# First attention of a fused transformer block: products of probabilities and values issued two key steps at a time, with three probability slots

## What was changed

The product of a key step no longer follows the scores of the next one. At every even step s from 2 on, after its scores, TensorE issues the products of s-2 and s-1 back to back; odd steps have no product. The last step's product of a chunk is issued in step 0 of the next chunk, after its scores, and ScalarE's copy of the finished sum moves there too, behind the exponentials of step 0. As the probabilities are needed for longer, `prob` has three slots instead of two, counted over all chunks, and ScalarE waits for the product of three steps ago instead of two. The third slot lies where the weights `w_qk` of the second attention were loaded; these are now loaded in the expert stage that follows, and the place of `x_row_of` is exchanged with theirs.

```diff
--- before.py
+++ after.py
@@ -512,7 +512,10 @@
         nsp = sb("nsp", [P, 2, G0, 3], BF16)
 
         O = XH[:, 0:QA]
-        prob = rows_all[:, 0:2 * G0 * WIDEST].rearrange("p (s h n) -> p s h n", s=2, h=G0)
+        slot = G0 * WIDEST
+        third = later["w_qk"].rearrange("p a b c -> p (a b c)")[:, 0:slot]
+        prob = [view.rearrange("p (h n) -> p h n", h=G0) for view in (rows_all[:, 0:slot], rows_all[:, slot:2 * slot], third)]
+        early = {k: view for k, view in later.items() if k != "w_qk"}
         pb = ctx.enter_context(nc.psum_tensor("t_ps", [P, 8, 512], F32))
         FW, QTURN, QPROJ, KEY, BW, VAL = (0, 1), 2, 3, (4, 6), 5, 7
 
@@ -677,9 +680,9 @@
 
                 sp.wait_ge(fw_done, n_ck)
                 parts_gone(sp)
-                for k, view in later.items():
+                for k, view in early.items():
                     sp.dma_start(view, io[k]).then_inc(later_in, 16)
-                sp.wait_ge(later_in, 16 * len(later))
+                sp.wait_ge(later_in, 16 * len(early))
                 rows_gone(sp, NS - 1)
                 for done in k_stacked + q_stacked:
                     sp.wait_ge(done, SPREAD)
@@ -836,7 +839,7 @@
                         pe.wait_ge(set_up, 3)
                         wait(pe, o_read, c)
                     for h in range(G0):
-                        last = pe.matmul(pb[32 * h:32 * h + D0 + 1, 4, 0:w], values[0:m, s, h, :], prob[0:m, s % 2, h, 0:w],
+                        last = pe.matmul(pb[32 * h:32 * h + D0 + 1, 4, 0:w], values[0:m, s, h, :], prob[(c * NT + s) % 3][0:m, h, 0:w],
                                          start=(s == 0), stop=(s == NT - 1), tile_position=(0, 32 * h))
                     last.then_inc(pv_done, 1)
 
@@ -858,7 +861,7 @@
                 def sums(c):
                     _, _, col, w = CH_[c]
                     if c == 0:
-                        pe.wait_ge(later_in, 16 * len(later))
+                        pe.wait_ge(later_in, 16 * len(early))
                     pe.wait_ge(o_read, c + 1)
                     pe.wait_ge(mu_free, len(ITEMS) + c - RING + 1)
                     pe.matmul(pb[:, 5 + (len(ITEMS) + c) % RING, 0:w], later["wp"][:, C:C + P], O[:, col:col + w],
@@ -870,6 +873,7 @@
                     pe.wait_ge(mu_free, needed[c])
                     if c == PACKED:
                         pe.wait_ge(qrest_ready, n_qg)
+                        pe.wait_ge(p_full, 2 * c * NT)
                     for s in range(NT):
                         end = upto[c * NT + s]
                         for g, step in LATE.items():
@@ -880,12 +884,15 @@
                         for pair in range(2):
                             scores(c, s, pair)
                             items_to(min(n + 1, end))
-                        if s:
+                        if s == 0 and c:
+                            product(c - 1, NT - 1)
+                        elif s and s % 2 == 0:
+                            product(c, s - 2)
                             product(c, s - 1)
                         items_to(end)
                         if c == nchunk - 1 and s % 2 == 0 and s // 2 < c:
                             sums(s // 2)
-                    product(c, NT - 1)
+                product(nchunk - 1, NT - 1)
                 sums(nchunk - 1)
 
             @block.vector
@@ -1111,8 +1118,16 @@
                         if i == step + 2:
                             q_second_part(g)
 
+                def attended(c):
+                    _, _, col, w = CH_[c]
+                    act.wait_ge(pv_done, (c + 1) * NT)
+                    if c == PACKED:
+                        parts_gone(act)
+                    act.activation(O[:, col:col + w], pb[:, 4, 0:w], ACT.Copy).then_inc(o_read, 1)
+
                 rows_gone(act, NS - 1)
                 act.wait_ge(bw_done, n_ck)
+                keys_gone(act, NS - 1)
                 for c in range(nchunk):
                     _, _, col, w = CH_[c]
                     for s in range(NT):
@@ -1125,16 +1140,15 @@
                                 q_first_part(q)
                             if g == step + 3:
                                 q_second_part(q)
-                        wait(act, pv_done, g - 1)
+                        wait(act, pv_done, g - 2)
                         for pair in range(2):
                             act.wait_ge(s_full, g * 2 + pair + 1)
                             scored = pb[0:m, pair, :].rearrange("p (h n) -> p h n", h=2) if c < PACKED else pb[0:m, 2 * pair:2 * pair + 2, :]
-                            act.activation(prob[0:m, s % 2, 2 * pair:2 * pair + 2, 0:w], scored[:, :, 0:w],
+                            act.activation(prob[g % 3][0:m, 2 * pair:2 * pair + 2, 0:w], scored[:, :, 0:w],
                                            ACT.Exp).then_inc(p_full, 1)
-                    act.wait_ge(pv_done, (c + 1) * NT)
-                    if c == PACKED:
-                        parts_gone(act)
-                    act.activation(O[:, col:col + w], pb[:, 4, 0:w], ACT.Copy).then_inc(o_read, 1)
+                        if s == 0 and c:
+                            attended(c - 1)
+                attended(nchunk - 1)
 
 
 def phase_f(nc, io, O, G, x_tm, ident, eps, later, rest_of_l1, l1_loads):
@@ -2040,7 +2054,7 @@
         bd3, iota8 = ctx.enter_context(nc.sbuf_tensor("bd3", [3, E1 * C], BF16)), keep("iota8", [P, RT, E1])
         rest_of_l1 = ((xqkv[C:P, :], 1.0), (wv[C:P], 0.0), (ones[:], 1.0), (nmx_all[:], 0.0), (es_all[:], 1.0), (diag_all[:], 0.0))
         wvT, w0, bd = keep("wvT", [C, 3, H1, C + 1]), keep("w0", [C, H1, C]), keep("bd", [1, E1 * C])
-        l1_loads = ((wvT, "wv1T"), (w0, "w0"), (bd, "bd"), (b0, "b0"), (bg, "bg"), (iota8, "iota8"))
+        l1_loads = ((later["w_qk"], "w_qk"), (wvT, "wv1T"), (w0, "w0"), (bd, "bd"), (b0, "b0"), (bg, "bg"), (iota8, "iota8"))
         phase_f(nc, io, XH[:, 0:QA], rows_G[:, :, 0, :], x_tm, ident, eps, later, rest_of_l1, l1_loads)
         phase_c(nc, io, x_tm, xqkv, nmx_all, es_all, diag_all, ident, ones, wv, wvT, w0, bd, bd3, later)
         phase_d(nc, io, xqkv, rows_G[:, R0:R0 + RT, 0, :], nmx_all, es_all, diag_all, ident, eps, wv, b0, bg, bd3, iota8, later, out)
@@ -2049,7 +2063,7 @@
 
 
 LATER = (("wp", P, C + P), ("rw1", P, 32), ("rw2", 33, E0), ("ew1", P, 3, P), ("ew2", P, 3, P), ("eb2", P, 3),
-         ("ew3", P, 3, P), ("eb3", 1, 3 * P), ("iota", P, FT, E0), ("x_row_of", P, XT), ("w_qk", P, H1, 3, P),
+         ("ew3", P, 3, P), ("eb3", 1, 3 * P), ("iota", P, FT, E0), ("w_qk", P, H1, 3, P), ("x_row_of", P, XT),
          ("w1", P, 2, P), ("wg", P, 2, E1), ("wd", P, 2, E1 * C))
 
 INDICES = ("row_of", "k_row_of", "v_row_of", "x_row_of")
```

## What the kernel has to compute

```python
def _L0_attn_ref(x, W_qkv, b_qkv, W_proj, b_proj):      # x: 4 x 3168 x 64, 4 heads of 16
    qkv = jnp.einsum('bnc,oc->bno', x, W_qkv) + b_qkv
    ...
    attn = jnp.einsum('bhnd,bhmd->bhnm', q, k) * SCALE
    attn = jax.nn.softmax(attn, axis=-1)
    out = jnp.einsum('bhnm,bhmd->bhnd', attn, v)
    out = out.transpose(0, 2, 1, 3).reshape(B, N, C)
    return jnp.einsum('bnc,oc->bno', out, W_proj) + b_proj
...
    h = _L0_tok_ref(x, ...)
    h = jnp.concatenate([h, txt], axis=1)
    h = h + _L0_attn_ref(_layernorm(h, axis=-1), ...)
    h = h + _L0_ffn_ref(_layernorm(h, axis=-1), ...)
    h = h + _L1_attn_ref(_layernorm(h, axis=-1), ...)
    h = h + _L1_ffn_ref(_layernorm(h, axis=-1), ...)
```

## Baseline

| what | value |
|---|---|
| time, median of 3 | 1562.71 us (1562.49 to 1565.75) |
| profiled execution: time, span | 1569.24 us, 1567.7 us (core 7, the slowest) |
| spans of the cores | 1523.9 to 1533.0 us (cores 0 to 3), 1552.6 to 1567.7 us (cores 4 to 7) |
| TensorE busy, whole span | 1393.0 us (89%) |
| VectorE busy, whole span | 1191.5 us (76%) |
| ScalarE busy, whole span | 978.6 us (62%) |
| maxima, L1008 | 721 of 629 ns, 421.1 us |
| exponentials, L1132 | 550 of 655 ns; a pair of the 832-wide ones 1.62 us |
| products with the values, L839 | 2200 of 421 ns, first at 321.3, last at 854.0 us |
| waits of TensorE for L1132 in 460 to 780 us | 1.2 us |
| waits of L1132 for the scores in 460 to 780 us | 96.6 us |

### Profiler output for the unedited kernel

The page is one execution under the profiler, slowest core; times in us unless marked ns, Lnnn a source line. Parts: engine busy times, 40 slices in busy tenths (PEclk is TensorE's granted clock), DMA queues, the critical chain, the costliest instruction groups (busy, mean ns, idle before and its releaser), DMA issues. The chain is left out here.

```text
span 1567.7 us, 33069 instructions; the slowest of 8 cores (1523.9 to 1567.7 us)
## 1 busy us (share of the span) xinstructions
PE 1393.0 (89%) x9919; PEld 832.1 (53%) x9919; DVE 1191.5 (76%) x2220; ACT 978.6 (62%) x1983; POOL 435.9 (28%) x456
## 2 busy tenths in 40 slices
PE   7999977488989999999998898269999999999948
PEld 5777755034434433333333444258888888886512
DVE  5777756579989998887756455169988999999844
ACT  2555555046656666777765344039999999999630
POOL 6787611700010000000000332523433443441112
PEclk9999998569999999999999799579999999999969
DMA  6000029963330000000000000000000000000000
GB/s 85 10 3 2 2 68 189 168 118 50 98 86 2 2 2 1 2 1 2 2 2 1 16 7 13 20 2 1 1 1 1 1 1 1 1 1 1 0 1 11
DMA packets 42467, 38.27 MB, mean 24 GB/s; under 512 B 32786, under 2 KB 37779, under 8 KB 42164
## 3 DMA queue, kind: packets, MB, share of 16 engines
q1 hardware_dynamic: 39722, 29.26, 9.7%
q0 software_dynamic: 2288, 6.44, 1.9%
q10 hardware_dynamic: 288, 0.46, 0.1%
HBM read 22.92 MB, written 13.22 MB: 23 GB/s over the span
## 5 line engine op out<-in xcount | busy, mean ns | idle before, releaser
L1008 DVE TENSOR_REDUCE t_mx<-t_ps 128x1 f32<-128x454 f32 (+1 forms) x721 | 421.1, 629 | 86.6 <-PE t_ps L808 66.5
L1132 ACT ACTIVATE rows<-t_ps 128x832 f32<-128x832 f32 (+7 forms) x550 | 335.2, 655 | 157.1 <-PE t_ps L827 148.3
L1616 DVE TENSOR_REDUCE nmx_all<-c_ps 128x1 f32<-128x912 f32 (+3 forms) x416 | 379.8, 974 | 31.6 <-PE c_ps L1535 30.2
L1704 ACT ACTIVATE c_ps<-c_ps,nmx_all 128x912 f32<-128x912 f32 (+3 forms) x416 | 372.4, 901 | 34.4 <-DVE nmx_all L1616 33.0
L1535 PE MATMUL c_ps<-c_stackq,c_stackk 128*128 128x456 f32 (+2 forms) x1456 | 361.3, 388 | 11.3 <-DVE c_stackk L1609 7.1
L1535 PEld LDWEIGHTS c_ps<-c_stackq,c_stackk 128*128 128x128 f32 (+1 forms) x1456 | 254.4, 189 | 83.9 <-issue 61.3
L808 PE MATMUL t_ps<-Ks,Qs 96*128 96x454 bf16 (+1 forms) x700 | 252.8, 374 | 37.1 <-DVE t_mx L1008 20.6
L827 PE MATMUL t_ps<-Qs,Ks 99*128 99x416 bf16 (+7 forms) x1100 | 230.3, 293 | 9.4 <-ACT rows L1132 6.0
L839 PE MATMUL t_ps<-rows,V 128*17 128x416 f32 (+6 forms) x2200 | 192.9, 421 | 0.6 <-ACT rows L1132 0.3
L808 PEld LDWEIGHTS t_ps<-Ks,Qs 96*128 96x128 bf16 x700 | 65.6, 98 | 174.3 <-issue 158.1
L827 PEld LDWEIGHTS t_ps<-Qs,Ks 99*128 99x128 bf16 (+1 forms) x1100 | 98.6, 101 | 111.1 <-issue 65.7
(11 more groups left out here) (247 smaller groups left out, 1665.4 us busy)
## 6 DMA issues: line engine op xcount, KB each, us to landing
Ks<-k_parts SPq DMA_DIRECT2D x18, 396.0 KB, 23.2
k_parts<-XH SPq DMA_DIRECT2D x9, 288.0 KB
h_rows<-rows SPq DMA_DIRECT2D x2, 896.0 KB
v_rows<-V SPq DMA_DIRECT2D x2, 850.0 KB, 40.3
h_rows<-rows SPq DMA_DIRECT2D x2, 768.0 KB
XH<-in_w_qk SPq DMA_DIRECT2D x1, 1536.0 KB
Qs<-q_parts SPq DMA_DIRECT2D x6, 208.0 KB, 7.4
XH<-in_x SPq DMA_DIRECT2D x3, 351.0 KB, 6.3
```

Source lines behind the costliest of these rows:

```text
L1008: dve.tensor_reduce(mx[:, t % 2, h, k:k + 1], pb[:, 5 + n % RING, 0:min(KU, N - k * KU)], AX.X, ALU.max, negate=True).then_inc(mu_free, 1)
L1132: act.activation(prob[0:m, s % 2, 2 * pair:2 * pair + 2, 0:w], scored[:, :, 0:w], ACT.Exp).then_inc(p_full, 1)
L1616: dve.tensor_reduce(nmx_all[0:w, G, n:n + 1], block_of(w, n % UT), AX.XY if len(places(n % UT)) == 2 else AX.X, ALU.max, negate=True).then ...
L1704: act.activation(scores, scores, ACT.Exp, bias=nmx_all[0:w, G, n:n + 1], accum_out=es_all[0:w, G, n:n + 1]).then_inc(exp_done, 1)
```

## Measured

The edit cost 2.1% of the run time.

The kernel got slower: 1593.04 us (median of 4 runs, 1589.56 to 1606.64) against 1562.6 us (1560.76 to 1565.75), a ratio of 1.0209 with a 95% interval of 1.0147 to 1.027. The profiled execution took 1593.41 us, with a span of 1591.9 us on core 1, the slowest.

What follows compares the result with a forecast made beforehand. TensorE was taken to set the pace where the change acts. Gains of 2 us up to 580 us, 10 us to 780 us and 5.5 us after, less 3.5 us of ScalarE waits, gave 14 us: 1548.5 us, range 1538 to 1561 us.

Steps and rivals of the forecast that it cites:

- the size of the saving on TensorE: Switches around products on TensorE: 0.23 us saved per group, 132 groups fewer over 11 chunks, at most 30 us.
- the waits for ScalarE: Odd steps, shorter for TensorE than ScalarE's 1.62 us pair of exponentials: new waits eat 3 to 4 us of gain.
- a gain of 5.5 us from 780 us on: From 780 us on, some 24 pairs of steps save 5.5 us.
- VectorE's stretch: Up to 580 us, where VectorE is nearly full: only 2 us of the saving counted on.
- The way to the other side: Two-product burst empties VectorE's ring of three banks: 0.2 us for some 60 pairs, 12 us, 1567 us; slower 0.09.
- the moved load and the slots: Later load of w_qk, beside the expert stage: costs nothing; the slots got no term of their own.

## Afterwards

### Why the prediction was wrong

The forecast was a gain of 14 us, to 1548.5 us. It became a loss of 30 us, to 1593.04 us.

**The main cause.** TensorE works off its matmuls in the order of the program, and two products of probabilities and values back to back (a burst) hold up everything behind them for 1.52 us at 416 columns: the scores for ScalarE's exponentials, and the items, whose maxima VectorE takes. In that time ScalarE and VectorE finish what they have and run dry: the exponentials have scores for one step ahead at most, the maxima a ring of three banks. Their lost time is then made up in series with TensorE, not beside it. With the pairing alone undone, and all the rest of the change kept, the kernel took 1565.04 us against 1565.82 us for the one before on the same chip (ratio 0.9982, interval 0.9943 to 1.002): the pairing is the whole loss.

**Right: the size of the saving on TensorE.** The prediction put the fixed cost of a separate group of products at 0.14 us behind it and 0.09 us ahead of it, 0.23 us in all. With exponentials and maxima both cut to half their length, so that neither held TensorE up at 416 columns, a pair of steps at 416 columns took 4.40 us instead of 4.62 us, and a 416-wide chunk 2.1 to 3.0 us less than the unpaired kernel with the same halving; twelve pairs at 0.23 us are 2.8 us. The Trainium skill, "TensorEngine Tiling (Array Packing)", Key Properties, says that a change of the tiling mode drains TensorE. These products stand in four column groups and their neighbours use the whole width, and a fixed cost of 0.23 us agrees with that, though no run here tells a drain from another fixed cost.

**Wrong: the waits for ScalarE.** The prediction gave them 3 to 4 us in all. It had seen that an odd step, without products, is shorter for TensorE than the 1.62 us of its two exponentials, and took this as a small remainder. It did not follow one pair of steps around its loop: burst 1.52, two items 0.40, scores until ScalarE starts 0.61, two exponentials 1.62, 0.14 to the scores that need the bank they free, those scores and an item 0.64. That is 4.93 us, where the forecast counted on 4.62 - 0.23 = 4.39 us and a little. With the pairing undone two steps took 4.62 us again. The miss is 0.54 us for each pair, by which three such chunks of twelve pairs would be 19 us off; they were 16 us off (7.9 us longer, where 8.3 us less, 36 pairs at 0.23 us, stood in the sum before the waits). The 416-wide chunks grew from 58.3, 58.4 and 55.4 us to 60.5, 61.5 and 58.0 us. With the exponentials halved the third fell to 51.9 us; before the change the same halving left it at 54.8 us, 0.6 us less than whole. ScalarE had spare time before the pairing, and has none of use after it. The last chunk, without items, grew from 40.1 to 44.2 us, where the ring plays no part: there TensorE waited for an exponential 12 times, 7.6 us in all, instead of once for 0.4 us. ScalarE was already on the path of that chunk before the change (40.1 us, and 35.1 us with the exponentials halved), where the forecast counted on a gain of 5.5 us from 780 us on; the last two chunks together lost 7.9 us.

**Wrong: VectorE's stretch.** The prediction counted on 2 us of gain in the stretch up to 580 us, as VectorE had 3 us of idle time in 120. Instead the chunks 2 to 6, which ended at about 602 us in the kernel before, lost 11.5 us. The 3 us of idle time were the room for a gain and also the margin against a loss. After the change VectorE's waits for items from 460 to 780 us are 49.0 us instead of 31.6 us, and the chunk of 384 columns, where it had been nearly full, grew most: 69.4 us instead of 63.5 us. With only the maxima halved it took 61.2 us, with only the exponentials halved 69.5 us, so there it is the ring. VectorE held this chunk up somewhat before the change too: with both halved and no pairs it took 60.3 us instead of 63.5 us. Items that wait for a bank also hold up the scores behind them, so ScalarE idles as well: in the trace of that chunk three items waited 0.18 us each in a row, and scores whose exponential had ended at about 574.94 us started at 576.24 us. The Trainium skill, "TensorE: Matmul & The Clock Gate", Step-by-step: what each phase is for, says that matmuls stay in program order and only weight loads are pulled ahead; those scores, ready and 1.3 us late behind items, agree with it.

**The way to the other side was named, and too small.** The burst that empties the ring was there, priced at 0.2 us for some 60 pairs, with a time of 1567 us. Its terms do not give that time: the forecast of 1548.5 us already held the waits for ScalarE, so 12 us more are 1560.5 us, or 1562.5 us without the 2 us of gain up to 580 us. The price of 0.2 us was near the truth at 272 columns, where halving the maxima gave back 2.0 and 2.2 us for twelve pairs, but the 384-wide chunk lost 5.9 us, 0.5 us a pair. And the ring was not alone. In truth both side engines ran dry: halving the exponentials alone gave 1575.16 us, halving the maxima alone 1573.66 us, and both together 1532.84 us. From 1593.04 us the first two save 18 and 19 us, and the two together 60 us, more than the sum: where one wait is gone, the other holds the chunk. The kernel before with both halved took 1544.53 us, so 18 of the 60 us are what this halving gives without pairs. These are single executions on more than one chip, but the profiles agree: between the first and the last copy of a sum the savings are 17.7, 18.7 and 54.3 us with pairs, and 16.2 us for both without.

**Right: the moved load and the slots.** They were expected to cost nothing, and with the pairing alone undone no loss can be measured (ratio 0.9982, 0.9943 to 1.002). That they would shorten the stage was not foreseen: from the first copy of a sum to the last it then took 483.9 us instead of 492.0 us, in part because the first copy now lies a step later. Which part of the change gives the rest was not tested.

**Left open.** With both halved the pairs still lost 3.7 us in the last chunk, 38.8 against 35.1 us, and gained nothing in the 384-wide one, 60.4 against 60.3 us. In the last chunk it is still ScalarE: TensorE waited for an exponential 12 times there, 4.8 us in all, against one wait of 0.2 us without pairs. In the 384-wide chunk the profile shows only 0.5 us of waits for the maxima, so the ring is not shown to be the reason, and the cause stays open. A deeper ring or scores for two steps ahead, which would keep the side engines fed through a burst, were not tried.

### What to carry to other kernels

On an engine that works in program order, batching its instructions saves its own switches and lengthens the gap in which the engines that it feeds get nothing. Before batching, set the gap beside the work that those engines have in store, and add up one period of the new loop through all engines. When the engine that is batched is busy 99% of the time and a fed engine 97%, as here, both numbers are margins, and a gap longer than the store can cost more than the batching saves, here 0.54 us against 0.23 us a pair. Test such a claim by making the fed engines shorter one by one and then together, chunk by chunk: here each alone hid half of the answer.

### What the runs showed of the hardware

- A product in four column groups between full-width matmuls costs an estimated 0.23 us beside its columns: 0.14 us behind it, from its 0.59 us at 272 columns and 0.83 us at 416 up to the next start, and 0.09 us ahead of it at 416 columns. Back to back this is paid once: two took 1.52 us at 416 columns instead of 2 x 0.83 us, and 1.04 us at 272 columns instead of 2 x 0.59 us.
- Near the end of the stage TensorE waits for VectorE's work on the last, small items (2.08 us on core 1 after the change), and on some cores the granted clock then fell from the full 2.4 GHz to half of it (1.2 GHz). On core 0 after the change TensorE was busy 3.51 of the 6 us in which it began to fall, and then the clock stood at 0.50 over two stretches of 6 us in a row; on core 7 it had been busy 3.92 of 6 us, with the same two stretches at 0.50. Their last chunk took 47.7 and 47.8 us. On core 1, also with 3.92 of 6 us busy and then 0.57 in one stretch ahead of the last chunk, it took 44.2 us at the full clock. Before the change core 7 had one stretch of 0.72 after 4.05 of 6 us busy, core 2 one of 0.57 after 4.05 us, and core 0 none after 3.99 us. So 3.5 us of the last chunk on cores 0 and 7 are the clock's, but the slowest core had little of it. Why it fell on one core and not on another is not shown.
